# Splitting the index into digits on GpSimd and ScalarE instead of VectorE

### What is the reference?

```python
for i in range(E):
    gate_feature = hidden_states * pe[i] @ gate_w + gate_b
    gate_weight, gate_idx = jax.lax.top_k(gate_feature, K)
    gate_weight = jax.nn.softmax(gate_weight, axis=-1)
    gathered = jnp.take_along_axis(hidden_states, gate_idx, axis=-1)
    y = y + _moe_mlp(gathered * gate_weight, eg_w[i], eu_w[i], ed_w[i])
```

### Which lines change?

The shift and the mask of VectorE are gone. ScalarE first copies the 512 indices to bf16 (`float_index`), GpSimd rounds to multiples of 16 by adding and subtracting a large constant and subtracts (`split_index`, three operations that wait for one another), and ScalarE then scales the high digit to bf16 and squares both digits (`cast_index`, one operation of 512 and one of 1024 columns instead of two of 1024). For the third part the cast moves from the start of the body to round 2. VectorE waits for the index copies before it overwrites an index. In SyncE's order the load of `xin` moves ahead of the placing of the third part.

```diff
--- before.py
+++ after.py
@@ -50,6 +50,7 @@
 BLOCKS = E + SHARED
 GATES = E // 2
 LOWEST = -3.0e38
+SNAP = 1.5 * 2.0 ** 27
 BATCH = 4
 EARLY = SHARED + 2 * BATCH
 
@@ -108,9 +109,10 @@
     if name == "shared" or (name == "batch" and q < 2):
         return 1 <= k <= TILES
     return k >= 2
-PART_PAIRS = [3, 6]
-SPLIT_STEPS = [ROUNDS * n + 1 for n in PART_PAIRS]
-CAST_ROUNDS = [24, 42]
+PART_PAIRS, FOUND_ROUND = [3, 6], 2
+SPLIT_ROUNDS = [22, 40]
+FLOAT_ROUNDS = [21, 39]
+CAST_ROUNDS, LAST_CAST_ROUND = [24, 42], 2
 SORT_INCS = 2 * 2 * ROUNDS * (E // 2)
 SPLIT = 3
 
@@ -550,6 +552,9 @@
         s_gp = sem("b_gate_product")
         s_g = sem("b_gate_copied")
         s_sort = sem("b_sort_chain")
+        s_found = sem("b_index_part_found")
+        s_flt = sem("b_index_floated")
+        s_floor = sem("b_index_floors")
         s_idx = sem("b_index_parts")
         s_cast = sem("b_index_cast")
         s_q = sem("b_terms_placed")
@@ -774,8 +779,6 @@
                         sp.dma_start(terms[c][64:128, half], squares[tokens]).then_inc(s_q, 16)
 
                 def body(k, parity):
-                    if gathers(k):
-                        place_terms(k - 1, PARTS - 1)
                     if sorts(k):
 
                         wait(sp, s_io, 16 * 6 * (k - 1 if with_image(k - 1) or with_image(k) else INSIDE))
@@ -783,6 +786,8 @@
                         sp.wait_ge(s_xtp, k + 1)
                         sp.sem_inc(s_held_sp, 1)
                         sp.dma_start(xin[:], x2_dram[bass.ds(128 * (k + 1), 128)]).then_inc(s_xin, 16)
+                    if gathers(k):
+                        place_terms(k - 1, PARTS - 1)
                     if gathers(k):
                         wait(sp, s_xsp, k - 1)
                         sp.sem_inc(s_held_sp, 1)
@@ -1083,13 +1088,24 @@
                     nc.scalar.activation(g[:, 2 * q:2 * q + 2, :].rearrange("p a b -> p (a b)"),
                                          p_misc[:, 0:2 * D], ACT.Copy).then_inc(s_g, 1)
 
+                def float_index(k, c):
+
+                    if c < PARTS - 1:
+                        act.wait_ge(s_found, len(PART_PAIRS) * k + c + 1)
+                    else:
+                        act.wait_ge(s_nmax, k + 1)
+                    wait(act, s_q, 64 * (PARTS * k + c))
+                    flat = idx[:].rearrange("p a b -> p (a b)")[:, c * WIDE:(c + 1) * WIDE]
+                    nc.scalar.activation(digits[:, 1], flat, ACT.Copy).then_inc(s_flt, 1)
+
                 def cast_index(k, c):
 
                     n = PARTS * k + c
-                    act.wait_ge(s_idx, 2 * (n + 1))
-                    wait(act, s_q, 64 * n)
-                    nc.scalar.activation(squares[:], digits[:].bitcast(U16), ACT.Square).then_inc(s_cast, 1)
-                    nc.scalar.activation(digits[:], digits[:].bitcast(U16), ACT.Copy).then_inc(s_cast, 1)
+                    act.wait_ge(s_idx, n + 1)
+                    floors = squares[:].rearrange("p a b -> p (a b)").bitcast(F32)
+                    nc.scalar.activation(digits[:, 0], floors, ACT.Copy, scale=-1.0 / LO).then_inc(s_cast, 1)
+                    act.wait_ge(s_cast, 2 * n + 1)
+                    nc.scalar.activation(squares[:], digits[:], ACT.Square).then_inc(s_cast, 1)
 
                 def mark(k, u):
 
@@ -1176,11 +1192,13 @@
                 def body(k, parity):
                     p = 1 - parity
                     if gathers(k):
-                        cast_index(k - 1, PARTS - 1)
+                        float_index(k - 1, PARTS - 1)
                     for r in range(UNITS + 1):
                         if gathers(k):
                             if r < UNITS:
                                 mark(k, r)
+                            if r == LAST_CAST_ROUND:
+                                cast_index(k - 1, PARTS - 1)
                             if r:
                                 copy_candidates(k, r - 1)
                             if r in EVICT_ROUNDS:
@@ -1200,6 +1218,8 @@
                             nc.scalar.activation(slot[:, 1, :], p_h[0:HALF, 256:512], ACT.Copy).then_inc(s_si, 1)
                         image_stage(k, r)
                         if sorts(k):
+                            if r in FLOAT_ROUNDS:
+                                float_index(k, FLOAT_ROUNDS.index(r))
                             if r in CAST_ROUNDS:
                                 cast_index(k, CAST_ROUNDS.index(r))
                             if r == X_ROUND:
@@ -1247,6 +1267,19 @@
                     p = 1 - parity
                     done = UNITS * (k - 1)
 
+                    def split_index(j, c):
+
+                        n = PARTS * j + c
+                        pool.wait_ge(s_flt, n + 1)
+                        pool.sem_inc(s_held, 1)
+                        whole, floors = digits[:, 1], squares[:].rearrange("p a b -> p (a b)").bitcast(F32)
+                        nc.gpsimd.tensor_scalar(floors, whole, 0.5 - LO / 2, SNAP, ALU.add, ALU.add).then_inc(s_floor, 1)
+                        pool.wait_ge(s_floor, 2 * n + 1)
+                        pool.sem_inc(s_held, 1)
+                        nc.gpsimd.tensor_scalar(floors, floors, SNAP, -1.0, ALU.subtract, ALU.mult).then_inc(s_floor, 1)
+                        pool.wait_ge(s_floor, 2 * n + 2)
+                        nc.gpsimd.tensor_tensor(whole, whole, floors, ALU.add).then_inc(s_idx, 1)
+
                     def normalise(j):
 
                         pool.wait_ge(s_rt, k)
@@ -1318,8 +1351,12 @@
                         if 0 <= u - IMAGE_ROUNDS[ATTEND] - 8 < 4:
                             split_rows(u - IMAGE_ROUNDS[ATTEND] - 8)
 
+                    if gathers(k):
+                        split_index(k - 1, PARTS - 1)
                     for u in range(UNITS + 1):
                         image_stage(u)
+                        if sorts(k) and u in SPLIT_ROUNDS:
+                            split_index(k, SPLIT_ROUNDS.index(u))
                         if gathers(k):
                             if u:
                                 keep(u - 1)
@@ -1333,20 +1370,10 @@
 
             @block.vector
             def _(dve):
-                def split_index(k, c):
-
-                    wait(dve, s_q, 64 * (PARTS * k + c))
-                    flat = idx[:].rearrange("p a b -> p (a b)")[:, c * WIDE:(c + 1) * WIDE]
-                    nc.vector.tensor_scalar(digits[:, 0].bitcast(U16), flat, 4, None,
-                                            ALU.logical_shift_right).then_inc(s_idx, 1)
-                    nc.vector.tensor_scalar(digits[:, 1].bitcast(U16), flat, LO - 1, None,
-                                            ALU.bitwise_and).then_inc(s_idx, 1)
-
                 def start(k, parity):
 
                     dve.wait_ge(s_sort, SORT_INCS)
                     dve.sem_clear(s_sort)
-                    split_index(k - 1, PARTS - 1)
                     nc.vector.tensor_scalar(nmax[:], w[1 - parity][:, :, 0], -1.0, None, ALU.mult)\
                         .then_inc(s_nmax, 1)
 
@@ -1393,6 +1420,9 @@
                         op = nc.vector.max_index(idx[:, 2 * pair + i, 8 * r:8 * r + 8], tops[i], feats[i])
                         if r == ROUNDS - 1:
                             op.then_inc(s_sort, 1)
+                        if r == FOUND_ROUND and i == 1 and pair in PART_PAIRS:
+
+                            op.then_inc(s_found, 1)
                         if r == 1 and i == 1 and pair:
 
                             op.then_inc(s_gf, 1)
@@ -1406,6 +1436,7 @@
                     if sorts(k):
 
                         wait(dve, s_tp, E // BATCH * (k - 2) + 2)
+                        wait(dve, s_flt, PARTS * k - 1)
                         dve.wait_ge(s_g, GATES * k + GATES // 2)
 
                         nc.vector.tensor_copy(carrier[:], eps[:])
@@ -1414,13 +1445,10 @@
                             if step == ROUNDS * E // 4:
 
                                 wait(dve, s_tp, E // BATCH * (k - 1))
+                                wait(dve, s_flt, PARTS * k)
                                 dve.wait_ge(s_g, GATES * (k + 1))
                                 nc.vector.tensor_copy(carrier[:], eps[:])
                             sort_round(parity, step // ROUNDS, step % ROUNDS)
-                            if step in SPLIT_STEPS:
-                                c = SPLIT_STEPS.index(step)
-                                dve.wait_ge(s_sort, 4 * ROUNDS * PART_PAIRS[c])
-                                split_index(k, c)
 
                         if gathers(k):
                             if step == NORMALISE_STEP:
```

### What does the profiler show before the change?

One profiled execution on the slowest core, in us unless ns is written; L12 is line 12 of the kernel. 1 busy time (PEld: TensorE's weight loads), 2 busy tenths in 40 slices (PEclk: granted clock), 3 DMA queues, 4 the chain that ended last, 5 costly groups with the idle time before them and its releaser, 6 DMA issues.

```text
span 17881.9 us, 328817 instructions
## 1 busy us (share of the span) xinstructions
PE 15267.4 (85%) x67322; PEld 9053.6 (51%) x67322; DVE 17273.4 (97%) x93614; ACT 11792.8 (66%) x21124; POOL 7913.5 (44%) x8105
## 2 busy tenths in 40 slices
PE   4888889888888888889888888888888888888888
PEld 2555555555555555555555555444444444444445
DVE  6999999999999999999999999999999999999996
ACT  2676767676767676767676666666666666666666
POOL 1444444444444444444444444444444444444444
PEclk6999999999999999999999999999999999999999
DMA  1100010101010101010101010000000000000000
GB/s 40 22 17 21 18 22 18 22 18 22 17 22 18 22 17 22 17 22 17 22 17 22 17 22 13 14 12 14 14 13 14 14 14 12 14 12 14 13 13 11
DMA packets 750801, 317.38 MB, mean 18 GB/s; under 512 B 583923, under 2 KB 663635, under 8 KB 748179
## 3 DMA queue, kind: packets, MB, share of 16 engines
q1 hardware_dynamic: 748371, 291.80, 7.8%
HBM read 91.59 MB, written 44.14 MB: 8 GB/s over the span
## 4 chain that ended last, share of the span: by engine, by line
DVE 41%; PE 36%; ACT 8%; SPq 8%; issue 5%; DMA 1%; POOL 0%; ACTq 0%; DVEq 0%; POOLq 0%; another core or an unknown queue 0%
DVE idx L1393 15%; DVE g L1401 14%; DVE w L1390 12%; PE acc L877 10%; PE p_cand L864 7%; SPq L744 6%; PE p_h L913 3%; PE pair L852 3%; PE p_misc L841 3%; PE p_y L925 3%; PE pair L853 3%; ACT w L1192 2%; ACT marks L1098 1%; PE p_h L906 1%; ACT cand L1104 1%
## 5 line engine op out<-in xcount | busy, mean ns | idle before, releaser
L1273 POOL TENSOR_TENSOR cand<-marks,cand 128x512 f32<-128x512 bf16 x4752 | 5529.9, 1164 | 7916.6 <-ACT cand L1104 7910.8
L1393 DVE FIND_INDEX8 idx<-w,g 128x8 uint16<-128x192 f32 x19008 | 6431.5, 349 | 0.0
L1098 ACT ACTIVATE marks<-pair,slot_bias 128x1024 bf16<-128x1024 f32 x4752 | 5281.4, 1111 | 1311.9 <-PE pair L853 1307.0
L1401 DVE MATCH_REPLACE8 g<-w,g 128x192 f32<-128x192 f32 x17424 | 5814.6, 340 | 0.0
L1390 DVE MAX8 w<-g 128x8 f32<-128x192 f32 x19008 | 5764.1, 344 | 0.0
L877 PE MATMUL acc<-cand,gather 128*128 128x512 f32 x9504 | 4919.6, 601 | 311.4 <-ACT gat L1110 303.3
L864 PE MATMUL p_cand<-marks,xbd 128*128 128x512 bf16 x14256 | 4026.2, 393 | 0.0
L852 PE MATMUL pair<-terms,pick 128*128 128x512 bf16 x4752 | 1888.9, 397 | 1212.2 <-ACT marks L1098 1105.7
L1104 ACT ACTIVATE cand<-p_cand 128x512 f32<-128x512 f32 x4752 | 2822.4, 594 | 27.2 <-PE p_cand L864 26.1
L877 PEld LDWEIGHTS acc<-cand,gather 128*128 128x128 f32 x9504 | 1818.3, 193 | 1113.1 <-ACT gat L1110 401.1
L864 PEld LDWEIGHTS p_cand<-marks,xbd 128*128 128x128 bf16 x14256 | 1431.7, 100 | 1812.8 <-issue 252.2
(11 more groups left out here) (147 smaller groups left out, 11279.2 us busy)
## 6 DMA issues: line engine op xcount, KB each, us to landing
terms<-digits SPq DMA_DIRECT2D x594, 128.0 KB, 2.3
terms<-squares SPq DMA_DIRECT2D x594, 128.0 KB, 2.3
xbd<-parts_scratch SPq DMA_DIRECT2D x4752, 3.0 KB
patches_b<-in_patches SPq DMA_DIRECT2D x60, 591.0 KB, 3.9
xin<-x_scratch SPq DMA_DIRECT2D x100, 96.0 KB, 1.9
xsh<-x_scratch SPq DMA_DIRECT2D x99, 96.0 KB, 2.1
h1t<-h_scratch SPq DMA_DIRECT2D x99, 96.0 KB, 1.9
out_rows<-res SPq DMA_DIRECT2D x99, 96.0 KB, 1.7
```

The source lines that it names most:

```text
L1098: nc.scalar.activation(marks[u % RING][:], pair[:], ACT.Relu, bias=slot_bias[:], scale=-1.0).then_inc(s_hot, 1)
L1273: nc.gpsimd.tensor_tensor(cand[u % DEEP][:], marks[u % RING][:, 1, :], cand[u % DEEP][:], ALU.mult).then_inc(s_kept, 1)
L1393: op = nc.vector.max_index(idx[:, 2 * pair + i, 8 * r:8 * r + 8], tops[i], feats[i])
L1401: nc.vector.match_replace(feats[i], tops[i], feats[i], LOWEST).then_inc(s_sort, 1)
```

### How fast was the old version?

| | before |
|---|---|
| time, median of 3 | 17882.03 us |
| the profiled execution, its own time | 17883.66 us |
| its span | 17881.9 us |
| VectorE (DVE) busy | 17273.4 us, 97% |
| TensorE (PE) busy | 15267.4 us, 85% |
| ScalarE (ACT) busy | 11792.8 us, 66% |
| GpSimd (POOL) busy | 7913.5 us, 44% |
| granted TensorE clock, mean | 0.929 |
| in 11500 to 17600 us (tiles without image), DVE busy | 6041.83 of 6100 us |
| in 400 to 11500 us (nearly all with image), DVE busy | 10878.97 of 11100 us |
| ACT copy of 128x512 from PSUM, L1104 | 594 ns each |
| ACT square of 128x1024 digits, L1091 | 1057 ns median |
| POOL product of 128x512, L1273 | 1164 ns each |

### What was expected?

VectorE was taken to bind the tiles without an image, a loop through ScalarE, SyncE and the image's store the 60 with one. -137 us in 39 tiles and +84 us in 60 gave -53 us: 17829 us, range 17755 to 17915.

### Did it help?

New time over old: 1.0034, so close to no change.

The changed kernel takes 17943.06 us (median of 7 runs, 17936.83 to 17952.43); the kernel before, run beside it, 17886.27 us (7 runs, 17876.79 to 17899.5). The ratio is 1.0034, with a 95% interval from 1.0025 to 1.0044: slower by 0.34%. The forecast was 17829 us, faster, with a range up to 17915.

A forecast was written before the change was run, and what follows sets the result against it.

The forecast's parts named there:

- That image bodies are bound by a loop of TensorE, ScalarE and SyncE, and gain nothing from a faster VectorE: 60 image tiles: from the cast of round 42 through SyncE's issues and the image's store to ScalarE; faster VectorE gains nothing.
- That the moved cast costs 1.7 us in each of them: Image tiles: the last part's cast, now in round 2 behind the store wait, puts 0.6 + 1.06 us on the loop.
- That GpSimd's three operations are free, at 3.5 us a part: GpSimd: three added operations of 512 columns, about 3.5 us a part; it is 44% busy and accumulation runs three rounds behind.
- That the shorter cast of round 42 gives back 0.45 us and the copies of the indices take 0.2 us: Image tiles: round 42's cast shrinks to about 1.66 us, -0.45; two index copies in PE's stretch cost about 0.2 in all.
- The image term as a whole: 60 image tiles: the moved cast, shorter cast of round 42 and index copies sum to +1.4 us a tile, +84 us.
- That the other bodies gain 3.5 us each, 137 us in 39: 39 tiles without an image: VectorE binds; removing its digit operations and the waits before them gains 3.5 us each, -137 us.
- The way to the other side that the prediction named: Image loop takes all extra ScalarE copies and GpSimd pauses: 192 us against 137, 17937 us; slower by over 0.2%, chance 0.15.

### Why was the prediction wrong?

The main cause of the measured outcome: in the 60 bodies that carry an image, the cast of the third part's digits was moved from the start of the body, where ScalarE had to wait for the store of the previous image anyway (400.1 us over 54 bodies), to round 2, behind that wait and ahead of the exponentials. With that cast in round 12 instead, and nothing else changed, the kernel took 17840.15 us (ratio to the kernel before 0.9982) where the change as made took 17943.06 us (1.0034), and the image body fell from 179.77 to 178.15 us. The two were measured on different occasions, each beside the kernel before; with GpSimd's three operations narrowed to 16 columns, the same move was measured on one chip and took the kernel from 17910.65 to 17826.42 us. Against this loss stands a gain in the other bodies that was only 52 us. The step of the prediction that failed is that gain, put at 137 us.

- **That image bodies are bound by a loop of TensorE, ScalarE and SyncE, and gain nothing from a faster VectorE.** Right, to within 0.2 us a body. With the digit operations left out of the kernel before altogether, only a signal in their place, an image body took 177.69 us against 177.85.
- **That the moved cast costs 1.7 us in each of them.** Right: 1.62 us measured by moving it alone to round 12, and 1.54 us with GpSimd's operations narrowed. From ScalarE's first copy behind the store's landing to its first exponential it is 6.14 us before, 7.46 us after, 6.14 us with the cast moved on.
- **That GpSimd's three operations are free, at 3.5 us a part.** Wrong in size and in effect. The rate was taken from a product of two tensors, 1164 ns for 512 columns; an addition with two constants on as many columns takes 1.93 us, so a part takes 5.0 us. That is long enough to hold up the products behind it: TensorE waited 179.3 us for GpSimd in place of 8.0, 1.7 us in each image body. Of this 0.3 to 0.4 us is paid in the length of an image body, measured by narrowing the operations to 16 columns with the cast in round 2 and in round 12.
- **That the shorter cast of round 42 gives back 0.45 us and the copies of the indices take 0.2 us.** With both of the causes above taken out, the image body was 177.84 us, the same as before. The two, and SyncE's new order, come to zero, not to the -0.25 us that was counted. The image term as a whole was put at +1.4 us a body, 84 us; it is +1.9 us, 113 us.
- **That the other bodies gain 3.5 us each, 137 us in 39.** This is the step that failed and turned the sign: it measured 52 us, and 52 against the 84 forecast for the image bodies already ends 32 us slower. A body without an image gained 1.3 us. The 3.5 us were busy time plus the idle time that stood before the digit operations, 123.4 us in 35 bodies. Two things were wrong with that sum. First, the idle time was read as a wait for the transfer of the earlier digits, since the code has such a wait there. The profile had put it down to "remote", which names no engine of this core, 45 times about 3 us over the whole span. After the change the same 45 waits, 127.8 us, stand before the next operation of VectorE, and without any digit operation in the kernel they are still 130.1 us. The program's two loops run over bodies 3 to 58 and 61 to 98, two bodies at a time, and so jump back 27 and 18 times, and 27 + 18 = 45: the waits stand at the first operation after the loop's jump. This idle time was 47.7 of the 123.4 us, 53 us in 39 bodies. Second, the durations of neighbouring operations on VectorE overlap in the records. By the starts of MAX8 in the timeline of 12000 to 13050 us, a round of the sort starts 1.83 us after the last one; with an undisturbed pair of digit operations between, 2.23 us, so the pair costs 0.40 us where its durations say 0.57. Over all 39 bodies, where some pairs met an operation of GpSimd, the two pairs inside the sort cost 44.6 us, and the third, between two bodies, 6.9 us. The gain of removing them was also measured with nothing moved to other engines: without the operations the kernel before took 17818.66 us against 17869.02, 50 us less.

The Trainium skill, "Runtime: NRT & Kernel Launch", section "Instruction fetch mechanics", says that a taken branch whose target is outside the loaded window must wait for a fetch. The count of 45 and the place at each loop's restart agree with that; that the wait is a fetch was not itself measured.

With the terms as measured, -52 in the other bodies and +113 in the image bodies, the sum is +61 us less 2 at the ends, which is the 59 us between the two profiled spans. The way to the other side that the prediction named, all of ScalarE's and GpSimd's extra work on the image loop, was not what happened: the extra index copies cost nothing, and the gain shrank instead. Its total of 17937 us comes near the measured 17943 by luck, 192 - 137 us in place of 113 - 52.

### What carries over to other kernels?

Before counting idle time in front of an operation as its own, ask whether it would move to the next operation when this one goes: "remote" at the first operation of a loop body, as often as the loop jumps back, stays. Take the cost of a small operation on a full engine from the spacing of the starts around it, not from its duration.

When two waits follow each other on an engine, work ahead of the last one can hide in it as long as that wait is longer than the work, and the same work behind it can be paid in full. The same 1.7 us of work in round 2 or in round 12 decided here between a ratio of 1.0034 and of 0.9982. A third place, at the start of the body as in the kernel before, was not run for the changed kernel.

### What did the runs show of the hardware that was not expected?

A small VectorE operation with a constant that starts inside a GpSimd operation can be held until that one ends. In the timeline of the kernel before:

```profile
12517.75 1.27 POOL L1263 TENSOR_TENSOR w<-gat,w 128x512 f32<-128x512 f32 x1
...
12518.00 1.17 DVE L1340 TENSOR_SCALAR digits<-idx 128x512 uint16<-128x512 uint16 x1
...
12519.09 0.28 DVE L1342 TENSOR_SCALAR digits<-idx 128x512 uint16<-128x512 uint16 x1
```

GpSimd's product runs from 12517.75 to 12519.02. The shift starts inside it and takes 1.17 us, to 12519.17; the mask behind it takes 0.28, as the shift does elsewhere. Of the 594 shifts and masks of the trace, 183 start inside a GpSimd operation, and 149 of these end 0.14 to 0.16 us after it. The same holds for `nmax` after the change, 128x16, with a median of 175 ns and a longest of 1089: in 32 of 99 bodies it starts inside the product of `w` and ends 0.03 us after it.

Seventeen shifts and masks ran through at their usual length, and there the GpSimd operation was the longer one. In the kernel before, 12 of the 4752 products of `cand` take over 1.3 us, where the median is 1.16; each of the 12 has a shift or a mask that starts in its first 0.17 us. After the change none takes over 1.18 us.

```profile
3628.37 1.59 POOL L1273 TENSOR_TENSOR cand<-marks,cand 128x512 f32<-128x512 bf16 x1 [1.47 <-ACT cand L1104]
...
3628.45 0.28 DVE L1340 TENSOR_SCALAR digits<-idx 128x512 uint16<-128x512 uint16 x1
```

With GpSimd's split on 16 columns `nmax` never met such a product:

```profile
L1380 DVE TENSOR_SCALAR nmax<-w x99: 174/175/177, 357.0 to 17738.5; 128x16 f32<-128x16 f32 x99
```

The sort's own instructions ran through GpSimd's operations with no such step: the longest MAX8 and FIND_INDEX8 of the kernel before take 372 ns, the longest MATCH_REPLACE8 364. The Trainium skill, "SBUF — State Buffer", section "SBUF: two separate sides", describes an exclusive lock between GpSimd and some modes of VectorE, held for a whole instruction; the trace agrees, with an end 0.15 us behind GpSimd's, and with delays on either side. It is part of why narrowing the digit operations left 183 us of their 255 us. Of the 594 narrowed operations, 485 took under 0.26 us, 81 us in sum; the other 109, each started inside a GpSimd operation, took 102 us, and such a hold does not depend on their width.
